# Reordered small TensorE work, fewer filler matmuls and a second store queue in a fused attention and mixture-of-experts kernel

## What was changed

The transpose of the norm vectors goes ahead of the fillers that stood before it; filler counts change, and one half-wide filler is added at the start. The load of the value bias vbb is issued earlier. The values matmuls go ahead of the first scores, and one filler there goes. ScalarE copies both xs ahead of both gx. The centred gate weights get a matmul, a bank and a tile of their own, behind the offsets. The fillers between and behind the offsets go or get fewer, the gate goes ahead of two expert-bias matmuls, the row of epsilons is spread over 128 partitions, two small VectorE table writes move, and ScalarE issues the last store.

```diff
--- before.py
+++ after.py
@@ -94,7 +94,7 @@
         slotid = sb("slotid", [CAP, NE])
         idbase = sb("idbase", [1, NCH, NE], F16)
         prefer = sb("prefer", [P, NCH, NE])
-        epsrow = sb("epsrow", [1, CPB, C + 1])
+        epsrow = sb("epsrow", [P, CPB, C + 1])
         eblk = sb("eblk", [LO + NE, SLOTS], F16)
         mhalf = sb("mhalf", [P, NCH])
 
@@ -105,7 +105,8 @@
         cols = sb("cols", [P, 2])
         colg = sb("colg", [P, 2])
         lw = sb("lw", [P, NE + P])
-        lw2 = sb("lw2", [P, 2 * C + NE])
+        lw2 = sb("lw2", [P, 2 * C])
+        gwc = sb("gwc", [C, NE])
         qkp = sb("qkp", [P, P])
         w1sum = sb("w1sum", [C, 3])
         wc = sb("wc", [C, 3, P])
@@ -189,7 +190,7 @@
         names = """d_x d_vec d_vecg d_vec2 d_wqk d_wvp d_wp d_w1a d_vb d_late d_w1 d_w2 d_out
             c_zero c_ident c_idd c_bias c_gmat c_ones c_nz c_warm c_fill c_table
             c_eblk c_cmat bias_hi bias_ok xr_hi xr_ok
-            wqk_T wvp_T w1a_T vec_T vecg_T vec2_T cols_ok colg_ok lw_ok wqk_ok wv_ok wc_ok qkp_ps qkp_ok w1_ok
+            wqk_T wvp_T w1a_T vec_T vecg_T vec2_T cols_ok colg_ok lw_ok gw_ps gw_ok wqk_ok wv_ok wc_ok qkp_ps qkp_ok w1_ok
             bn_step w1_sum w1_cen
             gn_st gn_mv gn_e2 gn_gs gn_step gn_sq gn_ve gn_rs xn_ok
             qk_ps q_ok k_ok v_ps v_ok vb_ok
@@ -203,8 +204,7 @@
         s = {n: sem(n) for n in names}
 
         IDENT16_OK, TRI_OK, SLOTNO_OK, SLOTID_OK, IDBASE_OK, PREFER_OK = range(1, 7)
-        W = (7, 3, 2, 0, 1, 4, 1, 2, 3, 2)
-        WF = (1, 1, 1)
+        W = (6, 5, 1, 0, 0, 2, 2, 2, 2, 4)
         block = ctx.enter_context(nc.Block())
 
         def twice(ap, shape):
@@ -237,7 +237,7 @@
 
 
         cols2, pwt = lw[:, 0:6], lw[:, NE:]
-        wtT, scb, gwc = lw2[:, 0:C], lw2[:, C:2 * C], lw2[0:C, 2 * C:]
+        wtT, scb = lw2[:, 0:C], lw2[:, C:2 * C]
         GB = 4
         OB = ((2, 2), (3, 4))
         rows = lambda b: slice(b * C, (b + 1) * C)
@@ -254,6 +254,7 @@
                 sp.dma_start(vecs[k:k + 1, :].rearrange("o (h r) -> o h r", h=HEADS)[:, :, 1:DH + 1],
                              v.rearrange("(o h d) -> o h d", o=1, h=HEADS)).then_inc(s["d_vec"], 16)
             sp.dma_start(wvp_n[0:C, :].rearrange("o (r c) -> o r c", r=2), twice(vw, [C, 2, C])).then_inc(s["d_wvp"], 16)
+            sp.dma_start(vbb[:, :], row(vb).to_broadcast([P, C])).then_inc(s["d_vb"], 16)
             sp.wait_ge(s["c_ones"], 10)
             for r in range(2):
                 sp.dma_start(wp_n[rows(r), :].rearrange("o (h r) -> o h r", h=HEADS)[:, :, 0:DH],
@@ -264,7 +265,6 @@
             sp.dma_start(gw32[:, :], gate_w).then_inc(s["d_vec2"], 16)
             for k, (w, n) in enumerate(((a_wt, C), (a_wq, DH), (a_wk, DH))):
                 sp.dma_start(w1n[0:n, k, 0:C], w).then_inc(s["d_w1a"], 16)
-            sp.dma_start(vbb[:, :], row(vb).to_broadcast([P, C])).then_inc(s["d_vb"], 16)
             for r in range(2):
                 sp.dma_start(w1_32[rows(r), :].rearrange("d (e f) -> d e f", e=NE), w1.rearrange("e d f -> d e f")).then_inc(s["d_w1"], 16)
             sp.dma_start(gb[:, :], row(gate_b).to_broadcast([P, NE])).then_inc(s["d_late"], 16)
@@ -275,9 +275,8 @@
             sp.dma_start(w2_32[:, :, :, :].rearrange("p e h d -> p e (h d)"),
                          w2.rearrange("e (p h) d -> p e (h d)", h=FH)).then_inc(s["d_w2"], 16)
 
-            for b in range(B):
-                sp.wait_ge(s["osb_ok"], (1, 3)[b])
-                sp.dma_start(out[b].rearrange("c h w -> c (h w)"), osb[:, b, :]).then_inc(s["d_out"], 16)
+            sp.wait_ge(s["osb_ok"], 1)
+            sp.dma_start(out[0].rearrange("c h w -> c (h w)"), osb[:, 0, :]).then_inc(s["d_out"], 16)
             sp.wait_ge(s["d_out"], 16 * B)
 
 
@@ -445,6 +444,8 @@
 
             pe.wait_ge(s["c_warm"], 1)
             keep_warm(W[0], 3)
+            mm(bank[3][:, 0:2 * P], ones_bf[:, :], ones_bf[:, :].unsqueeze(1).to_broadcast([P, 2, P]), start=True, stop=True,
+               skip_group_check=True)
 
             pe.wait_ge(s["c_gmat"], 1)
             pe.wait_ge(s["gn_e2"], 1)
@@ -454,9 +455,9 @@
             pe.wait_ge(s["d_wqk"], 32)
             nc.tensor.transpose(bank[0][:, 0:P], wqk_n[:, :], ident[:, :]).then_inc(s["wqk_T"], 1)
 
-            keep_warm(W[1], 3)
             pe.wait_ge(s["d_vecg"], 32)
             nc.tensor.transpose(bank[6][:, 0:2], vecg[:, :], ident[0:2, 0:2]).then_inc(s["vecg_T"], 1)
+            keep_warm(W[1], 3)
             pe.wait_ge(s["d_wvp"], 16)
             nc.tensor.transpose(bank[1][:, 0:C], wvp_n[0:C, :], ident[0:C, 0:C]).then_inc(s["wvp_T"], 1)
             keep_warm(W[2], 3)
@@ -546,12 +547,17 @@
 
                 X = bank[EB[0][0]]
                 pe.wait_ge(s["e_ok"], 2 * HP)
-                pe.wait_ge(s["c_cmat"], 1)
                 pe.wait_ge(s["w1_cen"], 1)
                 nc.tensor.transpose(X[:, 0:C], w1s[:, :], ident[0:C, 0:C])
                 pe.wait_ge(s["w1_cen"], 2)
-                mm(X[:, C:2 * C], ones[0:C, :], bnd[:, :], start=True, stop=True)
-                mm(X[:, 2 * C:2 * C + NE], cmat[:, :, :].rearrange("c r k -> c (r k)"), gw32[:, :], start=True, stop=True).then_inc(s["w1a_T"], 1)
+                mm(X[:, C:2 * C], ones[0:C, :], bnd[:, :], start=True, stop=True).then_inc(s["w1a_T"], 1)
+
+            def gate_weights():
+
+                pe.wait_ge(s["c_cmat"], 1)
+                pe.wait_ge(s["d_vec2"], 112)
+                pe.wait_ge(s["en_exp"], NCH)
+                mm(bank[AB[1]][0:C, 0:NE], cmat[:, 0, :], gw32[:, :], start=True, stop=True).then_inc(s["gw_ps"], 1)
 
             def residual_T(b):
 
@@ -616,7 +622,7 @@
             def column_eps(b):
 
                 pe.wait_ge(s["g_ok"], b + 1)
-                mm(bank[XB[b]][:, 0:CPB * (C + 1)], ones[0:1, :], epsrow[0:1, :, :].rearrange("o a c -> o (a c)"), start=True,
+                mm(bank[XB[b]][:, 0:CPB * (C + 1)], ones[:, :], epsrow[:, :, :].rearrange("p a c -> p (a c)"), start=True,
                    stop=False, skip_group_check=True)
 
             def counts():
@@ -658,6 +664,8 @@
             def t1_T(b):
 
                 pe.wait_ge(s["t1_ok"], 1)
+                if b == 1:
+                    pe.wait_ge(s["gw_ok"], 1)
                 for c in range(CPB):
                     ch = b * CPB + c
                     last = nc.tensor.transpose(bank[AB[b]][0:C, ch * P:(ch + 1) * P], t1[:, ch, :], ident[:, :])
@@ -667,7 +675,7 @@
                 pe.wait_ge(s["t1T_ok"], b + 1)
                 for c in range(CPB):
                     ch = b * CPB + c
-                    last = mm(bank[GB][:, ch * NE:(ch + 1) * NE], t1T[:, ch * P:(ch + 1) * P], gwc, start=True, stop=True)
+                    last = mm(bank[GB][:, ch * NE:(ch + 1) * NE], t1T[:, ch * P:(ch + 1) * P], gwc[:, :], start=True, stop=True)
                 last.then_inc(s["lg_ps"], 1)
 
             b1v = b1hl[:, :].rearrange("e (p h) -> e h p", h=FH)
@@ -746,9 +754,8 @@
             for b in range(B):
                 project(b, 0)
                 project(b, 1)
-            keep_warm(W[4], 3)
+            values()
             scores(0)
-            values()
             scores(1)
             project_again()
             maxima(0)
@@ -778,23 +785,19 @@
             offsets_in(1)
             column_eps(0)
             column_eps(1)
-            pe.wait_ge(s["en_exp"], 1)
-            keep_warm(WF[0], 6)
             offsets(0)
-            keep_warm(WF[1], 6)
             offsets(1)
+            gate_weights()
             keep_warm(W[5], 6)
             second_bias(0)
             numbering()
-            keep_warm(WF[2], 6)
             t1_T(0)
             t1_T(1)
-            pe.wait_ge(s["t1_ok"], 1)
             keep_warm(W[6], 3)
+            gate(0)
+            gate(1)
             expert_bias(0, 0)
             expert_bias(0, 1)
-            gate(0)
-            gate(1)
             keep_warm(W[7], 7)
             second_bias(1)
             expert_bias(1, 0)
@@ -886,7 +889,7 @@
 
             def weights_in_2():
                 act.wait_ge(s["w1a_T"], 1)
-                a.activation(lw2[:, :], bank[EB[0][0]][:, 0:2 * C + NE], ACT.Copy).then_inc(s["w1_ok"], 1)
+                a.activation(lw2[:, :], bank[EB[0][0]][:, 0:2 * C], ACT.Copy).then_inc(s["w1_ok"], 1)
 
             def t0T_out(b):
                 act.wait_ge(s["t0T_ok"], b + 1)
@@ -918,6 +921,10 @@
                     ch = b * CPB + c
                     a.activation(ul[:, ch, :], bank[TB[b]][:, P + c * C:P + (c + 1) * C], ACT.Identity,
                                  scale=lrs[:, 0, ch:ch + 1]).then_inc(s["ul_ok"], 1)
+
+            def gate_weights():
+                act.wait_ge(s["gw_ps"], 1)
+                a.activation(gwc[:, :], bank[AB[1]][0:C, 0:NE], ACT.Copy).then_inc(s["gw_ok"], 1)
 
             def t1_out(b):
                 act.wait_ge(s["t1_T"], b + 1)
@@ -971,8 +978,8 @@
             expert_weights(3)
             weights_in_2()
             t0T_out(0)
```

(12 more changed lines are left out.)

## The program it belongs to

```python
# layer 0: group norm (8 groups), 1x1 convolutions q, k, v, attention of 4 heads of 16 over 256 positions
x_norm = group_norm(x, gn_w, gn_b)
q, k, v = (conv1x1(x_norm, w, b).reshape(B, 4, 16, 256) for w, b in ((qw, qb), (kw, kb), (vw, vb)))
attn = softmax(einsum('bhdn,bhdm->bhnm', q, k) * 0.25)
x = conv1x1(einsum('bhnm,bhdm->bhdn', attn, v).reshape(B, C, H, W), pw, pb) + x
t = to_tokens(x)                                   # (2, 256, 64)

# layer 1, attention on xc = layer norm of t, transposed
energy = einsum('bno,bom->bnm', Wq xc, Wk xc)
attn = softmax(energy);  attn = attn / (1e-06 + attn.sum(axis=1, keepdims=True))
d = xc - einsum('bcn,bnm->bcm', xc, attn)
t = t + xc^T + relu(batch_norm(Wt d + bt))^T

# layer 1, mixture of 8 experts on h = layer norm of t, one expert a token, capacity 80
logits = h @ gate_w + gate_b;  probs = softmax(logits);  idx = argmax(probs)
pos = position of the token among those of its expert;  kept = pos < 80
y = (relu(h @ w1[idx] + b1[idx]) @ w2[idx] + b2[idx]) * prob * kept
out = from_tokens(t + nan_to_num(y))
```

## Where the time went without the edit

| what | us |
|---|---|
| time, median of 2 runs (54.70 to 54.74) | 54.72 |
| the profiled execution: its time, its span | 54.67, 52.9 |
| granted TensorE clock over the span | 1.00 |
| TensorE busy: matmul, weight load | 45.6 (86%), 31.0 (59%) |
| VectorE, ScalarE, GpSimd busy | 34.8, 23.1, 24.2 |
| fillers (line 443): busy, count | 9.9, 28 |
| transpose of the norm vectors (line 459) begins; the channel scale gA (line 1042) begins | 6.01; 6.55 |
| VectorE's last wv begins (line 1181, two chunks); t1 is written (line 1187) | 33.23; 33.74 to 34.16 |
| transposes of t1 (line 663); gate matmuls (line 670) | 34.61 to 35.21; 35.65 to 36.60 |
| the second norm's power on GpSimd (line 331); logits scaled (line 1193) | 35.37 to 36.41; 36.73 |
| dispatch matmuls begin (line 701) | 40.01 |
| last copy into osb on VectorE (line 1358) | 49.98 to 50.26 |

### Profiler output for the unedited kernel

The page is one execution under the profiler, slowest core; times in us unless marked ns, Lnnn a source line. Parts: engine busy times, 40 slices in busy tenths (PEclk is TensorE's granted clock), DMA queues, the critical chain, the costliest instruction groups (busy, mean ns, idle before and its releaser), DMA issues.

```text
span 52.9 us, 1219 instructions
## 1 busy us (share of the span) xinstructions
PE 45.6 (86%) x414; PEld 31.0 (59%) x414; DVE 34.8 (66%) x126; ACT 23.1 (44%) x59; POOL 24.2 (46%) x56
## 2 busy tenths in 40 slices
PE   1999979959989999998399999999967999999700
PEld 0325444646566745794398988366324689997400
DVE  3993053299995929789049985962859778749700
ACT  0371247020229599741349983042951862404200
POOL 4960400697098708999988335026000299200000
PEclk9999999999999999999999999999999999999999
DMA  0410210002799994000000000000000000000022
GB/s 0 121 29 0 37 13 1 14 11 49 227 221 210 189 233 109 6 0 0 0 0 0 0 12 6 0 0 6 0 0 0 0 0 0 0 12 0 0 50 50
DMA packets 3966, 2.13 MB, mean 40 GB/s; under 512 B 1639, under 2 KB 3959, under 8 KB 3960
## 3 DMA queue, kind: packets, MB, share of 16 engines
q1 hardware_dynamic: 3672, 1.99, 18.4%
q10 hardware_dynamic: 288, 0.07, 0.6%
HBM read 1.92 MB, written 0.13 MB: 39 GB/s over the span
## 4 chain that ended last, share of the span: by engine, by line
PE 43%; SPq 19%; DMA 11%; POOL 11%; DVE 5%; issue 3%; DVEq 0%; POOLq 0%
DMA b2n<-in_L_ffn_b_dram 11%; POOL w L405 6%; PE pair L443 6%; PE pair L724 4%; PE pair L740 4%; PE pair L701 4%; PE pair L614 3%; PE pair L654 3%; SPq L266 3%; SPq L263 3%; SPq L269 2%; PE pair L713 2%; SPq L259 2%; PE pair L828 2%; PE pair L647 2%
## 5 line engine op out<-in xcount | busy, mean ns | idle before, releaser
L443 PE MATMUL pair<-ones_bf 128*128 128x512 bf16 x28 | 9.9, 460 | 1.1 <-DVE ones_bf L1011 1.1
L412 POOL TENSOR_SCALAR comb<-slotrow,slotid 80x512 f16<-80x512 f16 x2 | 3.3, 1644 | 5.3 <-ACT slotrow L941 5.3
L1059 DVE TENSOR_REDUCE nz<-pair 128x4 f32<-128x1024 f32 x4 | 4.7, 1222 | 1.0 <-PE pair L489 1.0
L443 PEld LDWEIGHTS pair<-ones_bf 128*128 128x128 bf16 x28 | 2.9, 118 | 4.1 <-issue 2.2
L880 ACT ACTIVATE e<-pair 128x1024 f32<-128x1024 f32 x4 | 3.9, 1021 | 1.6 <-PE pair L515 1.6
L405 POOL TENSOR_TENSOR w<-w,w 128x512 f16<-128x512 f32 x4 | 4.5, 1149 | 0.1
L515 PE MATMUL pair<-qs,qk 32*128 32x256 f32 x32 | 2.8, 401 | 0.3 <-ACT qs L876 0.2
L489 PE MATMUL pair<-qk 32*128 32x256 f32 x32 | 2.3, 399 | 0.8 <-ACT vone L871 0.6
L1244 DVE TENSOR_SCALAR comb<-slotrow,slotid 80x512 f16<-80x512 f16 x6 | 2.3, 416 | 0.4 <-ACT slotrow L941 0.4
L701 PE MATMUL pair<-disp,x2t 128*128 128x320 f16 x8 | 1.9, 297 | 0.8 <-DVE disp L1237 0.8
L724 PE MATMUL pair<-w,hid 128*80 128x64 f32 x32 | 2.5, 236 | 0.0
(11 more groups left out here) (211 smaller groups left out, 114.1 us busy)
## 6 DMA issues: line engine op xcount, KB each, us to landing
w<-in_L_ffn_w_dram SPq DMA_DIRECT2D x3, 512.0 KB, 7.1
xa<-in_x_dram SPq DMA_DIRECT2D x1, 128.0 KB, 2.1
out_dram<-osb SPq DMA_DIRECT2D x2, 64.0 KB, 2.0
wqk_n<-in_L_conv_qw_dram ACTq DMA_DIRECT2D x1, 32.0 KB, 2.3
wqk_n<-in_L_conv_kw_dram ACTq DMA_DIRECT2D x1, 32.0 KB, 2.4
wvp_n<-in_L_conv_vw_dram SPq DMA_DIRECT2D x1, 32.0 KB, 2.3
wp_n<-in_L_conv_pw_dram SPq DMA_DIRECT2D x2, 16.0 KB, 2.2
vbb<-in_L_conv_vb_dram SPq DMA_DIRECT2D x1, 32.0 KB, 3.9
```

The lines of the kernel that those rows point to most:

```text
L412: g.tensor_scalar(comb[:, e, :], slotrow[:, :], slotid[:, e:e + 1], None, ALU.is_equal).then_inc(s["comb_ok2"], 1)
L443: mm(bank[k][:, :], ones_bf[:, :], ones_bf[:, :].unsqueeze(1).to_broadcast([P, 4, P]), start=True, stop=True, skip_group_check=True)
L1059: v.tensor_reduce(out, pair[SB[b] // 2 + hp][:, :, :].rearrange("p h (c n) -> p h c n", c=CPB), AX, ALU.max, negate=True).then_inc(s["s_ma ...
```

## On the chip

New time over old: 0.978, so faster.

| | before | after |
|---|---|---|
| time, median, us | 54.82 (54.58 to 55.41, 10 runs) | 55.28 (53.30 to 58.74, 11 runs) |
| ratio after to before, with its 95% interval | | 0.978 (0.968 to 0.988) |
| the profiled execution: time, span | 54.67, 52.9 | 55.28, 53.5 |
| granted TensorE clock over the span | 1.00 | 0.93 |
| TensorE busy | 45.6 (86%) | 48.1 (90%) |

The ratio compares the fast executions alone, of which the changed kernel has only two in eleven (53.30 and 54.06 us). Taken from 54.8 us before, it stands for 53.6 us after (54.8 x 0.978). Seven of the other nine took 54.95 to 55.40 us, one 54.16 and one 58.74 us, so the median is 0.8% higher than before. The interval of the ratio reaches to both sides of 2%. The profiled execution is one of 55.28 us. So its trace shows both what the change gives and what disturbs it.

The account below looks back on a forecast made before the run. The prediction took b2n's load and GpSimd to bound the first half, with no gain, and TensorE's path behind the energies to bind after. Its 0.6 there plus 0.15 us at the stores took 54.72 to 53.95 us, range 53.35 to 54.6.

Parts of the forecast that it names:

- The first half: Up to lrs, written at 25.24 us: set by b2n's load and GpSimd, not by what the change speeds up; counted nothing.
- b2n is issued and lands as before, and lrs stays near 25.2.: First half: vbb only changes places with other issues, so b2n's landing at 19.88 us and lrs stay; no gain.
- xn, the normalized input: First half: norm vectors turned ahead of the fillers let xn be written some 0.3 to 0.5 us earlier.
- The wait of the second scores: First half: putting values ahead of scores removes a wait of the second scores; nothing counted for it.
- Without the fillers t1 was to come 0.5 us earlier.: Behind the energies: without both offset fillers the last wv begins at 32.75 instead of 33.23 us, so t1 comes 0.5 earlier.
- The limit by the terms up: Behind the energies: once the offsets end near 32.3 us, up, ready at 32.66, binds the last wv.
- At the logits 0.5 to 0.7 us were to be passed on: At the second norm's power on GpSimd: 0.5 to 0.7 us of the gain passes on; 0.6 taken.
- The end of the wait on the gate: Gate no longer behind two expert-bias matmuls (0.44 us), so it ends before the second norm's power on GpSimd.
- The fillers added ahead of the dispatch matmuls: Ahead of the dispatch: the added fillers fit into idle time; no cost counted.
- The second queue for stores: At the end: a second queue finishes its issue near 50.9 instead of 51.08 us; 0.15 us gained.
- ScalarE's new order of the copies xs and gx: First half: TensorE still waits for lrs before the second product, so the new order gives nothing.
- The way to a slower kernel: After the energies: TensorE's clock falls in the thinner stretch, fp32 matmuls stretch, about 55.4 us; slower by over 2% 0.07.

## Looking back

### Why the forecast of a small gain held, and what it had wrong

The time in the least disturbed executions fell by 2.2% (ratio 0.978), from about 54.8 to 53.6 us; 53.95 had been forecast, with a range of 53.35 to 54.6. The median, 55.28 us, lies outside that range. So the forecast held for what the path can give, not for what most executions did, and both have to be explained. Below, the late part means all of the change that acts behind the scores of layer 0, the new store included, and the early part the rest.

**The main cause of the gain is the shorter path from lrs, the inverse deviation, to the gate logits: 11.53 us before, 10.82 us after.** With the late part of the change alone it was 10.83 us, and the ratio 0.978 as well. Three pieces make it up:

- The two fillers between the offsets. With them put back into the late part, from lrs to t1, the tokens behind layer 1's attention, it took 8.30 us instead of 8.08: 0.22 us.
- The epsilon row over 128 partitions. In the chain of waits its four matmuls took 0.64 us with one partition and 0.50 us with 128, and from the start of the offsets' inputs (line 597 before, line 601 of the late part) they began 0.93 us later before and 0.83 us later after. Together 0.24 us. No run changed this row alone; it is read from the traces. How the 0.46 us up to t1 divide between the row and the fillers depends on which goes first, since t1 comes by the later of two ways: through TensorE, or through GpSimd's up, which was ready 7.46 us behind lrs both before and in the late part. Through TensorE the offsets ended 7.79 us behind lrs before, 7.54 with the new row and the fillers in, 7.18 without the fillers. By these numbers the fillers taken out of the kernel before, with its old row, would have brought about 0.35 us, and the row then about 0.1; that is an estimate.
- The gate ahead of two expert-bias matmuls, and no filler ahead of t1's transposes. From t1 to the logits it took 2.99 us before and 2.75 us after, 0.24 us, with and without the offset fillers. The logits had waited for the gate and now wait for GpSimd's power.

Then the store: 0.82 us from the last copy to the last issue before, 0.59 us after, 0.23 us. And the value bias loaded early: b2n, a late load of an expert bias on which GpSimd waits ahead of lrs, came to it at 19.50 to 19.76 us instead of 19.93 to 20.04, and lrs, where nothing else was late, at 24.77 to 25.03 instead of 25.20 to 25.29. The sum, 0.71 + 0.23 + 0.2 to 0.4, is 1.1 to 1.3 us, and with the late part and the early bias load together the kernel took 53.41 us beside 54.68: 1.27. In the trace of that kernel, an execution of 53.54 us beside the 54.67 traced before, the three are 0.72, 0.25 and 0.17 us, 1.14 together, and the executions differ by 1.13.

Point by point:

- The first half was to be set by the load of b2n and by GpSimd, so that a faster TensorE gives nothing there. Right for a TensorE that comes earlier: the early part without the late one gave 0.2 us at most, 54.46 us at best against 54.68 at best. What wasn't asked is what a later TensorE costs there.
- "b2n is issued and lands as before, and lrs stays near 25.2." This step failed. The place among the issues didn't change, but what travelled with b2n did: the 32 KB of the value bias, issued at 10.6 us just ahead of the expert weights, had delayed it. With the bias issued at 4.7 us, b2n took 5.52 and 5.78 us from issue to landing instead of 6.08 to 6.24, and with that load alone moved lrs came 0.18 to 0.26 us earlier. By which way the one load delays the other isn't shown.
- xn, the normalized input, was to be written 0.3 to 0.5 us earlier. In the trace of the changed kernel VectorE began xn at 6.32 us instead of 7.05, but the first projection began later, at 8.31 instead of 7.52: five fillers stood ahead of it, which at 0.45 us each took 2.25 us. Neither the projections nor lrs gained by it. The wait of the second scores, 0.56 us before, did go, but TensorE then stood idle behind the scores instead.
- Without the fillers t1 was to come 0.5 us earlier. The total was right, 0.46 us; but it was put down to the fillers alone, which are worth 0.22 us, or by the estimate above 0.35 us had they gone first. The epsilon row, counted at nothing, gives the rest; that the total came out is in part luck. The limit by the terms up was seen rightly: the last wv waits for them.
- At the logits 0.5 to 0.7 us were to be passed on, 0.6 in the sum. It was 0.71. The end of the wait on the gate was foreseen.
- The fillers added ahead of the dispatch matmuls were to fit into idle time. At the full clock they do: from the logits to the dispatch 3.26 us with them and 3.28 before. At 1.2 GHz they don't: in the profiled execution four of them took 1.51 us on the path, and it was 3.55 us.
- The second queue for stores was to give 0.15 us. It was 0.23. (And 54.72 less the sum of 0.75 is 53.97, not 53.95.)
- ScalarE's new order of the copies xs and gx was to give nothing. Right: from lrs to the start of the offsets' inputs 3.94 us before and 3.94 us in the late part with the fillers.
- The way to a slower kernel was a falling clock behind the energies, by thinner work there, with 0.07 for a kernel slower by over 2%. Such a fall did come, from 39.2 to 42.6 us, though behind a stretch in which TensorE was busy without a pause; it was put down to the wrong thing. The larger loss came ahead of it, in the early part, which the forecast had counted at nothing.

**Why the median isn't lower: lrs comes a microsecond late.** In the profiled execution of 55.28 us lrs came at 26.20 instead of 25.20 us. The first fillers ran at the lower rate, so the transposed scores began 0.61 us late (15.33 instead of 14.72), and at 15.3 us the clock fell, so they took 2.30 instead of 1.35 us; GpSimd's slack was used up and it waited 0.85 us for lve, the input of lrs. The second fall made the way from the logits to the dispatch 0.27 us longer (3.55 instead of 3.28) and that from there to the last copy 0.28 us longer (10.53 instead of 10.25). These losses, 1.00 + 0.27 + 0.28, less the gains of 0.71 and 0.23, are 0.61 us, which is what this execution took over the one traced before (55.28 less 54.67). With the early part alone lrs came at 26.21 us without any recorded fall ahead of it; and of the seven executions of the changed kernel between 54.95 and 55.40 us four have a granted clock of 1.00 over the whole span. So a recorded fall isn't needed for such a time. Those four weren't traced, so that the lower rate at the start made them is likely and not shown; three of the ten executions before the change, 55.32 to 55.41 us, lie as high.

The changed kernel took 53.30 to 58.77 us in 18 executions of two measurements. Where the second was made, two kernels without the early part (one of them with its bias load) took 53.28 to 54.14 us in eight. Two things are seen in the traces. First, the time at which TensorE leaves its lower rate varies while its work up to 4 us is the same: with the new order of the early fillers, the timeline has five of them at 2.31 us in two traces and at 1.45 and 1.25 us in two others, and the first projection begins anywhere from 6.95 to 8.31 us. With the old order, in five traces, it begins at 7.02 to 7.61 us. Where the change of rate came latest, the projections and values also ran at the lower rate, and lrs began at 26.21 us with the early part alone. The Trainium skill, "TensorE: Matmul & The Clock Gate", Part 1, says that what decides on the rate isn't started anew with the kernel, so that the point of change moves from run to run. By that rule the same kernel would show several such points, and it did. The page also warns that the recorded events of the clock are not always reliable, and these traces agree: 1.00 is recorded where fillers took 0.45 us each.

Second, with values ahead of the scores TensorE has no work between the second scores and the first maxima, and executions near 58.8 us occurred in three measurements, each of a kernel with that order (58.74, 58.77, 58.87); none of the 16 executions of the kernels with values between the scores and the late part in took more than 54.87 us, and none of the kernel before more than 55.41. In the one that was profiled the clock was at 1.2 GHz from 14.1 to 31.2 us. That the pause brings the fall isn't shown. It isn't enough by itself: of four traces with it the clock fell in two (at 14.1 and 15.3 us) and didn't in two, and TensorE was busy only 0.38 us of the two microseconds from 24 to 26 with the late part alone and no fall followed. Nor is it needed: three traces have a fall between 37 and 40 us, and TensorE had been busy without a pause right before each. No run put a filler into the pause.

### What to carry to other kernels

Ask of each filler and each one-row matmul on the path what it costs after the last input is there: here two fillers, one matmul form and one place in the order were worth 0.1 to 0.35 us each. Two of them led to the same wait, and there what one brings depends on whether the other has gone, so take pieces out one by one and both ways round before giving each a price. Fillers that fit into idle time at the full clock can stand on the path at half of it, as the four ahead of the dispatch did. A load that nobody waits for can still delay the one that everybody waits for, so look at what travels beside the last-landing transfer and not only at its place in the queue. Work moved forward on TensorE leaves a pause behind it and more work at the lower rate ahead; judge such a change by many executions, since a single one of 53.3 or of 55.3 us shows only one of the outcomes.

### What the runs showed of the hardware that was not expected

- The same fp32 matmul of 130 columns, four instructions of it, took 0.64 us in the chain with a weight of one partition by 128 and 0.50 us with 128 by 128.
- A transfer of 32 KB, put 6 us earlier, let another one issued 3 us behind its old place land 0.3 to 0.7 us sooner after its issue (6.08 to 6.24 us before, 5.52 and 5.78 after).
- The granted clock was recorded as 1.00 while 128x512 bf16 fillers followed each other at 0.45 us, twice the 0.21 to 0.27 us of later ones; early in a trace the distance of the fillers tells the rate, and the recorded clock doesn't.
- In one execution the granted clock stayed at 1.2 GHz for 17 us, from 14.1 to 31.2, while TensorE was busy all the time (4.00 of 4.00 us from 24 to 28).
- The clock fell at 38.2 us after TensorE had been busy without a pause from 34 us on, and in the same execution it didn't fall behind the two microseconds from 24 to 26, of which TensorE was busy 0.38.
